# Masked keys moved ahead of a group's norm, gates and a bias moved to TensorE, and clock-holding matmuls taken out

## The edit

Masked keys and values: on ScalarE the keys of batch 1, the values of batch 0, the split of the output weights and of the output bias, the first row of maxima and the first expert weights now come before group 1's last norm. VectorE weighs group 1 in two halves between maxima. Group 1's four transposes move from ahead of batch 0 into it, both pairs through bank 0. The output bias is added by one more matmul per output (two rows of `bo2`, high and low part, against ones) and no longer by POOL. The gates of batch 5 and of image tile 0 go from VectorE to TensorE, as those of 6, 7 and image tiles 1 and 2 did already. All four `keep_awake` calls go, and the transposes of the second expert tile move behind four of the first expert's eight steps.

```diff
@@ buffers and lists
-        x1t = [probs[:, i * TG * D:(i + 1) * TG * D].rearrange("p (b n) -> p b n", b=TG) for i in range(2)]
+        x1t = [probs[:, 0:TG * D].rearrange("p (b n) -> p b n", b=TG), sb("x1t1", [P, TG, D], f32)]
-        turn = (bank[3], bank[4], *bY)
+        turn = (bank[3], bank[4], bQ, bQ)
-        LAST = ((6, 0, 0, 6, P), (1, 1, 3, B + 1, img_rows(1)[1]), (7, 0, 1, 7, P), (2, 1, 4, B + 2, img_rows(2)[1]))
+        LAST = ((5, 0, 1, 5, P), (0, 1, 2, B, img_rows(0)[1]), (6, 0, 0, 6, P), (1, 1, 3, B + 1, img_rows(1)[1]), (7, 0, 1, 7, P), (2, 1, 4, B + 2, img_rows(2)[1]))
@@ POOL
-                if t == 1:
-                    bias_txt(1)
-                if 2 <= t < 2 + IT:
-                    bias_img(t - 2)
@@ ScalarE
                 exps(t)
+                if t == 0:
+                    transposed_txt(2)
                 if t + 1 < B:
                     v_rows(t + 1)
+                if t == 0:
+                    transposed_txt(3)
...
-            normalise_txt(1, 1)
             keys_by_head(1)
             v_rows(0)
             w_small_high(O_COLS, 5)
+            act.wait_ge(ld_rows, 16)
+            act.activation(bo2[0:1, :], row("bo")[0:1, :], ACT.Copy, scale=WS).then_inc(bo_parts, 1)
+            act.activation(bo_hi[RG:RG + 1, :], row("bo")[RG:RG + 1, :], ACT.Copy, scale=WS).then_inc(bo_parts, 1)
             maxima_high(0)
-            transposed_txt(1)
             w_split(*w_halves[0])
+            normalise_txt(1, 1)
             for t in range(B):
                 batch(t)
@@ VectorE, batch
-                if t >= 2:
+                if 2 <= t < 7:
                     gate(t - 2, 0, t % 2, t - 2)
                 if t == 7:
-                    image_gate(0)
+                    rows_only(5, 0, 1, P)
+                    rows_only(0, 1, 2, img_rows(0)[1])
...
+                if t == 0:
+                    transposed_txt(2)
+                    dve.wait_ge(bo_parts, 2)
+                    v.scalar_tensor_tensor(bo2[RG:RG + 1, :], row("bo")[RG:RG + 1, :], WS, bo_hi[RG:RG + 1, :],
+                                           ALU.mult, ALU.subtract).then_inc(bo_ok, 1)
                 normalise(t, 0)
+                if t == 0:
+                    transposed_txt(3)
@@ VectorE, before the batches
             maxima(0)
-            weigh_txt(1)
+            weigh_pair(1, 0)
             maxima_last(0)
+            weigh_pair(1, 1)
             maxima(1)
             maxima_low(0)
+            weighed_txt(1)
             maxima_last(1)
-            transposed_txt(1)
@@ TensorE, output
-                        last = mm(bk[0:m, 0:D], at(a, k), w[:, k, :], start=k == 0 and c == 0, stop=k == K2 - 1 and c == 2)
-                last.then_inc(wops[u].sem, 1)
+                        mm(bk[0:m, 0:D], at(a, k), w[:, k, :], start=k == 0 and c == 0, stop=False)
+                mm(bk[0:m, 0:D], ones2[:, 0:m], bo2[:, :], start=False, stop=True).then_inc(wops[u].sem, 1)
@@ TensorE, batch
                 if t >= 1:
                     text_output(t - 1)
+                else:
+                    pe.wait_ge(nm_lo.sem, nm_lo.at(1))
+                    transpose_txt(1, 0)
...
                 products(t, 1)
+                if t == 0:
+                    pe.wait_ge(tt_lo, B // 2 - 1)
+                    transpose_txt(1, 1)
@@ TensorE, before the batches
-            pe.wait_ge(cleared, 1)
-            keep_awake(12, bank[5], zeros[:, 0:P], zeros)
-            transpose_txt(0)
-            keep_awake(6, bank[5], zeros[:, 0:P], zeros)
+            transpose_txt(0, 0)
+            transpose_txt(0, 1)
             for i in range(IT):
                 transpose_img(i)
-            keep_awake(4, bank[5], zeros[:, 0:P], zeros)
...
             maxima_rows(0)
+            maxima_last(1)
             project(2, 0)
             project(2, 1)
-            maxima_last(1)
-            transpose_txt(1)
@@ TensorE, after the batches
             pe.wait_ge(ex.sem, ex.at(B - 1))
-            pe.wait_ge(ynorm.sem, ynorm.at(B - 1))
             gate_rows(0)
             gate_rows(1)
-            text_output(7)
             gate_logits(0)
             gate_logits(1)
-            image_output(2)
             gate_rows(2)
             gate_rows(3)
+            text_output(7)
+            image_output(2)
             gate_logits(2)
             gate_logits(3)
+            gate_rows(4)
+            gate_rows(5)
+            pe.wait_ge(ynorm.sem, ynorm.at(B - 1))
+            gate_logits(4)
+            gate_logits(5)
@@ TensorE, experts
-            keep_awake(10, bank[7], onesb, cb[:, 0:512])
             expert_x(0, 0, 0)
-            expert_x(1, 1, 0)
             for n in range(KF):
                 first(0, 0, e, n)
+                if n == 3:
+                    expert_x(1, 1, 0)
```

More of the change, by code:

```diff
@@ L130, in program @@
                 for i in range(2)]
+        bo2 = sb("bo2", [2 * RG, D], f16)
+        bo_hi = sb("bo_hi", [2 * RG, D], f16)
+        ones2 = sb("ones2", [2 * RG, P], f16)
         bqk64 = sb("bqk64", [P, 4], f32)
@@ L273, in program @@
         txt_n = [steps(f"txt_n{i}", "n0 n1 n2 n3") for i in range(2)]
-        txt_bo = steps("txt_bo", "b")
+        bo_parts, bo_ok = sem("bo_parts"), sem("bo_ok")
         prep = sem("prep")
         tt_ps, tt_hi, tt_lo = sem("tt_ps"), sem("tt_hi"), sem("tt_lo")
-        for x in (txt_a, txt_b, *txt_off, *txt_rs, *txt_n, txt_bo):
+        for x in (txt_a, txt_b, *txt_off, *txt_rs, *txt_n):
             x.head = 0
@@ L305, in program @@
         wlo = steps("wlo", "l0 l1")
-        LAST = ((6, 0, 0, 6, P), (1, 1, 3, B + 1, img_rows(1)[1]), (7, 0, 1, 7, P), (2, 1, 4, B + 2, img_rows(2)[1]))
+        LAST = ((5, 0, 1, 5, P), (0, 1, 2, B, img_rows(0)[1]), (6, 0, 0, 6, P), (1, 1, 3, B + 1, img_rows(1)[1]), (7, 0, 1, 7, P), (2, 1, 4, B + 2, img_rows(2)[1]))
         gxt, gcp, glog = (steps(n, "t") for n in ("gxt", "gcp", "glog"))
         gated = sem("gated")
+        blog = (bS[0], bS[1], bY[0])
         for x in (gxt, gcp, glog):
@@ L446, in _ @@
             w_small_low(O_COLS, 7)
[L448 to L456, removed]
             def image_columns(b):
@@ L478, in _ @@
             w_low(*w_halves[0])
-            pool.wait_ge(ld_rows, 16)
-            bias_txt(0)
-            pool.wait_ge(img, 4 * IT + 2)
             for t in range(B):
@@ L545, in normalise_txt, with transposed_txt @@
                                    bias=off_txt[:, u, b:b + 1], scale=rs_txt[:, u, b:b + 1]).then_inc(txt_n[u].sem, 1)
[L547 to L552, removed]
+            def transposed_txt(q):
+                act.wait_ge(tt_ps, q + 1)
+                act.activation(xT[:, 0, :, 2 * q:2 * q + 2, IMG:T],
+                               turn[q][:, :].rearrange("p (k b n) -> p k b n", k=K2, b=2), ACT.Copy).then_inc(tt_hi, 1)
             def images_high(i):
@@ L572, in _ @@
             transposed_txt(0)
+            transposed_txt(1)
             for i in range(IT):
@@ L662, in _, with gate_columns @@
             w_small_high(O_COLS, 5)
+            act.wait_ge(ld_rows, 16)
+            act.activation(bo2[0:1, :], row("bo")[0:1, :], ACT.Copy, scale=WS).then_inc(bo_parts, 1)
+            act.activation(bo_hi[RG:RG + 1, :], row("bo")[RG:RG + 1, :], ACT.Copy, scale=WS).then_inc(bo_parts, 1)
             maxima_high(0)
-            transposed_txt(1)
             w_split(*w_halves[0])
+            normalise_txt(1, 1)
             for t in range(B):
                 batch(t)
-            turned(7)
-            for n in range(len(LAST)):
+            def gate_columns(n):
                 m = LAST[n][4]
@@ L675, in _ @@
                                ACT.Copy).then_inc(gcp.sem, 1)
+            gate_columns(0)
+            gate_columns(1)
+            turned(7)
+            for n in range(2, len(LAST)):
+                gate_columns(n)
             act.activation(gelu_first[:, :], zero[:, :], ACT.Gelu).then_inc(spare, 1)
@@ L735, in embed_txt, with weigh_pair, weighed_txt @@
                     statistics_txt(0, g)
[L737 to L744, removed]
+            def weigh_pair(g, half):
+                h = h_txt[:, TG * g + 2 * half:TG * g + 2 * half + 2, :]
+                dve.wait_ge(txt_n[0].sem, txt_n[0].at(g, f"n{2 * half + 1}"))
+                v.tensor_tensor(h, h, over_two(row("ln_w")), ALU.mult).then_inc(txt_b.sem, 1)
+                dve.wait_ge(txt_b.sem, txt_b.at(g, f"w{half}"))
+                v.tensor_tensor(h, h, over_two(row("ln_b")), ALU.add).then_inc(txt_b.sem, 1)
+            def weighed_txt(g):
                 for k in range(TG):
@@ L748, in weigh_txt, with transposed_txt @@
                 statistics_txt(1, g)
[L750 to L755, removed]
+            def transposed_txt(q):
+                dve.wait_ge(tt_hi, q + 1)
+                x = xT[:, :, :, 2 * q:2 * q + 2, IMG:T]
+                v.tensor_tensor(x[:, 1], turn[q][:, :].rearrange("p (k b n) -> p k b n", k=K2, b=2), x[:, 0],
+                                ALU.subtract).then_inc(tt_lo, 1)
```

(42 more changed lines are left out.)

## The program it belongs to

```python
h = concatenate([embed_image(x, ...), embed_text(ids, ...)], axis=1)   # text: layer norm with ln_w, ln_b
u = layernorm(h)
Q, K, V = u @ Wq.T + bq, u @ Wk.T + bk, u @ Wv.T + bv                  # 16 heads of 16, rotary Q and K
att = softmax(where(causal, rope(Q) @ rope(K).T / sqrt(16), -1e10))
h = h + (att @ V) @ Wo.T + bo
u = layernorm(h)
idx = argmax(softmax(u @ Wg + bg), axis=-1)
y = gelu(u @ W1[e] + b1[e]) @ W2[e] + b2[e]                            # of the one expert e = idx
h = h + y
```

## Where the time went without the edit

| what | us |
|---|---|
| time, median of 3 runs (lowest to highest) | 303.15 (303.12 to 303.56) |
| profiled execution, its own time | 300.92 |
| its span | 298.9 |
| busy TensorE / VectorE / ScalarE / POOL | 239.9 / 195.2 / 136.2 / 101.2 |
| TensorE's granted clock over the span | 0.932 |
| VectorE, four weighings of group 1 (L742, L744), 39.24 to 41.97 | 2.7 |
| VectorE, statistics of group 1 (L747 to L717), 41.89 to 43.77 | 1.9 |
| VectorE, last maxima of one batch (L841, 1320 columns) | 1.53 |
| TensorE, row of maxima of a batch (L1260, six matmuls) at 51.75, clock 0.50 | 1.50 |
| the same at 62.31, clock 1.00 | 0.83 |
| VectorE, eight gate products in batch 7 (L909), 166.72 to 170.22 | 3.5 |
| POOL, first gather of rows issued (L512), 194.97 to 196.09 | 1.12 |

### Profiler output for the unedited kernel

The page is one execution under the profiler, slowest core; times in us unless marked ns, Lnnn a source line. Parts: engine busy times, 40 slices in busy tenths (PEclk is TensorE's granted clock), DMA queues, the critical chain, the costliest instruction groups (busy, mean ns, idle before and its releaser), DMA issues.

```text
span 298.9 us, 10367 instructions
## 1 busy us (share of the span) xinstructions
PE 239.9 (80%) x3953; PEld 183.9 (62%) x3953; DVE 195.2 (65%) x490; ACT 136.2 (46%) x282; POOL 101.2 (34%) x107
## 2 busy tenths in 40 slices
PE   0588634888989898989888736259999999999992
PEld 0353512656767676767657625127888888888881
DVE  6879891465769797979667873725566565566541
ACT  1055407188686858585857612003433433433330
POOL 5634312064372535352426152022222233322112
PEclk9999995699999999999999985559999999999998
DMA  5799000000303050504051211022121111221000
GB/s 152 247 355 391 5 0 2 0 3 12 135 8 140 2 178 5 178 4 177 4 178 41 67 63 58 3 70 72 35 72 55 48 55 54 90 63 53 20 10 0
DMA packets 7722, 23.21 MB, mean 78 GB/s; under 512 B 1805, under 2 KB 2319, under 8 KB 6529
## 3 DMA queue, kind: packets, MB, share of 16 engines
q1 hardware_dynamic: 5504, 16.52, 15.7%
q0 software_dynamic: 2176, 6.07, 6.6%
HBM read 18.53 MB, written 4.54 MB: 77 GB/s over the span
## 4 chain that ended last, share of the span: by engine, by line
PE 62%; DVE 22%; ACT 6%; issue 5%; DMA 2%; POOL 2%; POOLq 0%; DVEq 0%; SPq 0%; ACTq 0%
PE banks L1488 7%; PE banks L1502 5%; DVE mx_b L841 5%; PE banks L1197 4%; PE banks L1490 4%; PE banks L1489 4%; PE banks L1334 4%; PE banks L1504 4%; PE banks L1503 4%; PE banks L1223 4%; PE banks L1269 4%; PE banks L1213 3%; ACT probs L612 3%; PE banks L1229 2%; PE banks L1260 2%
## 5 line engine op out<-in xcount | busy, mean ns | idle before, releaser
L687 ACT ACTIVATE junk<-banks,col 128x128 f32<-128x128 f32 x112 | 31.9, 368 | 71.3 <-PE banks L1490 71.3
L1488 PE MATMUL banks<-probs,wh 128*128 128x128 f16 x224 | 46.3, 220 | 0.3 <-issue 0.2
L1490 PE MATMUL banks<-probs,wl 128*128 128x128 f16 x224 | 46.0, 218 | 0.0
L1489 PE MATMUL banks<-probs,wh 128*128 128x128 f16 x224 | 45.9, 218 | 0.0
L841 DVE TENSOR_REDUCE mx_b<-banks 128x8 f32<-128x512 f32 (+2 forms) x24 | 26.8, 1144 | 24.4 <-PE banks L1223 24.4
L475 POOL TENSOR_TENSOR wl<-shared,wh 128x1024 f16<-128x1024 f32 x16 | 33.9, 2138 | 20.0 <-ACT wh L638 20.0
L512 POOL DMA_INDIRECT shared<-tokrows,from_rows x14 | 13.9, 996 | 62.4 <-DVE shared L1095 50.8
L1502 PE MATMUL banks<-wh,probs 128*128 x112 | 30.7, 274 | 0.6 <-DVE probs L1104 0.3
L1504 PE MATMUL banks<-wl,probs 128*128 x112 | 30.5, 272 | 0.0
L1503 PE MATMUL banks<-wh,probs 128*128 x112 | 30.5, 272 | 0.0
L1488 PEld LDWEIGHTS banks<-probs,wh 128*128 x224 | 21.6, 96 | 7.6 <-issue 2.7
(11 more groups left out here) (185 smaller groups left out, 605.6 us busy)
## 6 DMA issues: line engine op xcount, KB each, us to landing
shared<-w_exp SPq DMA_DIRECT2D x8, 1024.0 KB, 5.5
tokrows<-rows SPq DMA_DIRECT2D x8, 256.0 KB, 3.8
rb<-rows_b SPq DMA_DIRECT2D x1, 1154.0 KB, 10.1
shared<-w_small SPq DMA_DIRECT2D x2, 512.0 KB, 6.6
shared<-patches SPq DMA_DIRECT2D x3, 296.0 KB, 4.1
shared<-w_patch SPq DMA_DIRECT2D x3, 256.0 KB, 4.4
rb<-rows_b SPq DMA_DIRECT2D x2, 256.0 KB, 4.4
tokrows<-rows SPq DMA_DIRECT2D x8, 64.0 KB
```

The costliest lines, as they stand in the source:

```text
L687: act.activation(gf[:, n, :], hidden[par][n // 4][:, (n % 4) * P:(n % 4 + 1) * P], ACT.Gelu, bias=col[:, bass.ds(e * KF + (6 + n), 1)], sc ...
L1488: mm(o, wh[k][:, bass.ds(at, P)], xs[par][:, 0, k, :], start=k == 0, stop=False)
L1489: mm(o, wh[k][:, bass.ds(at, P)], xs[par][:, 1, k, :], start=False, stop=False)
L1490: last = mm(o, wl[k][:, bass.ds(at, P)], xs[par][:, 0, k, :], start=False, stop=k == K2 - 1)
```

## Timing with the edit

Change in run time: -4.1%.

| | before | after |
|---|---|---|
| time, median (lowest to highest), us | 303.36 (303.12 to 304.29) | 291.38 (289.37 to 292.41) |
| ratio to before | 1 | 0.959 (95% interval 0.953 to 0.965) |
| profiled execution, own time | 300.92 | 289.37 |
| its span | 298.9 | 287.3 |

The account below looks back on a forecast made before the run. Before the first batch the path was taken to run through VectorE and ScalarE, not TensorE. Terms -5.5 - 2.1 - 1.0 - 0.8 + 0.7 = -8.7 us gave about 294.5 us, range 290.8 to 298.8.

Parts of the forecast that it names:

- early stage: Before the first batch and in batch 0: keys come at once, less clock loss and batch 0's added work; minus 5.5 us.
- VectorE's gates: Batch 7: eight gate products leave VectorE, whose next work waits for the text output; minus 2.1 us at batch 6's normalised rows.
- output order after the batches: After the batches: image output no longer waits behind eight gate matmuls, 1.4 us, less two half-clock bias matmuls, 0.4; minus 1.0.
- start of the experts: Before the experts: without ten holding matmuls minus 2.5 us, first expert's matmuls at half clock plus 1.7; together minus 0.8.
- bias matmuls: Output bias added by matmuls on TensorE in seven batches; plus 0.7 us.
- charge for the clock: First projections: without the held clock they start at 1.2 instead of 2.4 GHz; 2 us charged.
- the forecast's own terms: VectorE from the end of batch 0's maxima to the row: weighings 2.7, maxima 3.3 and 1.8, statistics 1.9, small steps 3.5.
- VectorE's named operations: VectorE ahead of the row: two weighings 2.7 us, last maxima of batches 0 and 1 3.3, batch 1's maxima 1.8, statistics 1.9.
- small steps and waits: VectorE between the end of batch 0's maxima and the row: about 3.5 us beside the named operations.
- batch 0 was to grow by 1.5 us: Batch 0 gains two transposes, their copies and subtractions and the split of the bias; 1.5 us.
- half clock through batch 0 and well into the experts: Strongest way to the other side: TensorE stays at 1.2 GHz, giving back some 5 us at each place, for 304.5 us.

## Review

### Why the prediction was right in direction and 3 us short

The forecast was 294.5 us against 303.15, and 291.38 was measured. It was a sum of five terms. Their measured values, from the two profiled executions: early stage, read at batch 3's row of maxima, -6.1 us (forecast -5.5), VectorE's gates -1.9 (-2.1), output order after the batches -2.1 (-1.0), start of the experts -1.5 (-0.8), bias matmuls 0.0 (+0.7). These add up to -11.6, the difference of the spans.

**The main cause of the outcome is the order of masked keys and norm.** In the kernel before, ScalarE's list had the norm of the second group of text tokens ahead of the masked keys of batch 1. The norm waits for VectorE's weighings and statistics and POOL's roots, so the keys, the maxima behind them and the whole pipeline waited for work that nothing needed until a batch later. With the old order put back alone, on ScalarE and VectorE, the kernel took 299.8 instead of 291.4 us: 8.4 of the 12.0 us. The row of maxima that the first batch waits for went back from 52.8 to 62.3 us, where it had stood in the kernel before. The forecast had this cause and laid the row at about 53 before its charge for the clock. (It calls the row batch 0's; it is batch 1's, taken in batch 0's turn.) Put back one at a time, this order, the gates and the late holding matmuls cost 8.4, 2.8 and 1.9 us, 13.1 together; as far as such parts add up, the rest of the change took back about 1 us of the 12.0.

**Inside the early term two errors partly cancelled.** The row of maxima was to come 9 us sooner, less 2 for the projections at half clock; it came 9.5 us sooner with the clock loss (1.8 us at the first maxima) already in it. From the end of batch 0's maxima to the row the forecast's own terms make 13.2 us, and the trace has 11.7: of this, VectorE's named operations took about 9.4 us (forecast 9.7) and small steps and waits about 2.3 (forecast 3.5). Against that, batch 0 was to grow by 1.5 us; batches 0 and 1 together grew by 3.4, the distance from row to row going from 15.0 to 17.4 and from 15.0 to 16.0. The step that failed was to add the moved transposes' operations as if each only took its own time: the projections of batch 3 wait for the last of them, a chain of transposes, a ScalarE copy and a VectorE subtraction that stands behind the reciprocal, and begin 3.3 us after the maxima instead of 1.1. With POOL's two subtractions of this batch held back, batch 0 still took 17.0 us, so of its 2.4 us more, 2.0 are this chain's and the split of the bias. In the kernel before, the two subtractions of these transposes (1.3 us) stood ahead of the row instead; no run put the transposes alone back, so what their move is worth by itself stays open.

The rest goes with VectorE waiting for POOL: one operation took 1.60 instead of 0.26 us and one 1.13 instead of 0.50, each until a POOL subtraction ended. The Trainium skill, page "SBUF — State Buffer", section "SBUF: two separate sides", says that a VectorE operation with two SBUF inputs and a GpSimd operation that reads SBUF take a shared port pair as an exclusive lock for the whole instruction. The trace agrees: both VectorE operations have two SBUF inputs, and both ended within 0.4 us after the POOL operation. With POOL's two subtractions held back, the first wait vanished, a wait of 1.83 us turned up a batch later, and the time stayed at 291.6 us. That these waits make up the whole of batch 1's 1.0 us is argued, not shown.

What the early holding matmuls are worth stays open as well: with all three sets back the kernel took 290.8 us, but the execution that was traced ran its first projections at half clock all the same.

**The gates were priced right.** The eight gate products on VectorE were to be worth 2.1 us at the normalised rows of batch 6, and 1.9 came there. With them put back alone the kernel took 294.2 us, 2.8 more; 2.1 of that came ahead of these rows.

**The output order was mis-sized, -1.0 for -2.1.** Moving the image output ahead of eight gate matmuls was to bring 1.4 us, less 0.4 for two bias matmuls at the half clock that the kernel before had behind the batches. But the moved gates gave TensorE transposes and gate matmuls where it had been idle for 4.8 us (171.7 to 176.5). It kept full clock until 174, and an output's six matmuls took 0.83 us instead of 1.35 to 1.45. With the gates back on VectorE, TensorE idled again, the clock averaged 0.61 where the output began, and the stretch from batch 6's rows to the gate maximum took 9.8 us, between the 11.1 of the kernel before and the 9.0 of the changed one: 1.3 us came with the order, 0.8 with TensorE kept at work.

**The start of the experts was mis-sized, -0.8 for -1.5.** Ten holding matmuls (results nobody reads, there to hold the clock) stood ahead of the first expert tile. They held it up for 1.9 us here, not 2.5: the forecast let the gathered rows land near 198 us, 3 us after the gather begins, and they land after 3.5. Put back alone, these matmuls cost 2.4 us there. But the half clock without them was to cost 1.7 us and cost 0.4: with them the kernel took 97.8 us from the first tile's copy to the end, without them 98.1. Most of this loss is there by the start of the second layer, 7.14 us after the copy in the kernel before and 7.45 in the changed one. Up to it, the first tile's steps of three matmuls started 0.24 us apart at full clock in the kernel before and 0.32 us apart at half clock in the changed one, so half the clock made them a third longer and not twice as long. What held TensorE back at full clock was not tried. With these ten matmuls back the kernel took 293.3 us, 1.9 more. The move of the second tile's transposes shows no gain: from the first copy to the end the kernel before, without it, took 97.8 us, as did the changed kernel with the ten matmuls back.

**The bias matmuls cost nothing in the batches.** From batch 3 on, a batch takes 15.03 us in both kernels. The seventh matmul of an output takes about 0.2 us, but not on the path that sets the batch.

The forecast feared half clock through batch 0 and well into the experts, at some 5 us each. In batch 0 it did not come: by batch 0's products every trace showed 1.00. At the experts it did, until 195.3 us in the changed kernel, 5 us into their matmuls, but it cost the 0.4 us above.

### What to carry to other kernels

Where an engine takes its list in order, ask of each item in front of a wait when its result is first needed: here one norm, needed a batch later, held the pipeline for more than 8 us. When work is moved into a pipeline, follow who waits for its last step instead of adding up its own time: the moved transposes and the split of the bias took 2.0 us in their batch, not the 1.5 of the sum. Matmuls that only hold the clock can cost more than they give back where real input may arrive before they end (2.4 us against 0.4 ahead of the experts); giving TensorE real work in its idle time held the clock without such a cost.

### What the runs showed that was not expected

The granted clock of the same early program differs from execution to execution. The changed kernel and four variants with the same program up to 60 us (the late holding matmuls back, the gates back, POOL's subtractions later, the kernel again) were at 0.50 for the first projections in every trace and then rose to 1.00. After that one stayed there, one fell back to 0.50 from about 50 to 53 us, one from 46 to 53 and two from about 45 to 55; batch 1's row of maxima stood at 52.8, 54.3, 54.7, 56.1 and 56.1. So about 3 us of this stage are a matter of the execution, and the trace from which the forecast's terms are judged above is the one at 52.8. Even the 22 early holding matmuls did not settle it: behind the same work and the same 2.9 us of idle time the projections ran once at 1.00 and once at 0.50. The Trainium skill, page "TensorE: Matmul & The Clock Gate", section "What's actually happening", calls the warm-up run-variable, with different counts of slow matmuls in runs of one kernel; these traces agree, their first rise coming between 34.6 and 37.6 us. What moved the row most was the later fall.
